# Eight row numbers fetched with one register load on SyncE

## The chip, the cores and the metric

The kernel runs on one core of a Trainium2 chip. The metric is the device time of one execution in microseconds (us); a profiled execution adds a trace with the start and length of each instruction.

## What is computed

One transformer block in float32 over 32 sequences of 128 tokens of width 128. First comes causal linear attention with 16 heads of 8 values on the layer-normed tokens, then a mixture of experts: each token goes to the two of eight experts that bid highest, and the two results are added to it. The second part, cut to what matters:

```python
x = x + attention(layernorm(x), ctx)                       # 4096 tokens
h = layernorm(x)
bids = sigmoid(h @ conf_w.T + conf_b) * wealth             # 8 experts
top_bids, selected = top_k(bids, 2)
w = softmax(top_bids)
ffn_e(h) = (silu(h @ gate_w[e].T) * (h @ up_w[e].T)) @ down_w[e].T   # 128 -> 512 -> 128
out = x + sum over the two selected e of  w_e * ffn_e(h)
```

## The kernel before

**Stages.** The attention runs over eight units of four sequences. While a unit's scores are worked on, the tokens of an earlier unit are routed: each token's row (its normed value in two float16 halves, its weight and its own number) is scattered twice into the DRAM table `by_expert`, sorted by expert. Then the experts run over 40 tiles of that table: tiles 0 to 27 and 36 to 38 are pairs (256 rows), tiles 28 to 35 and 39 are singles (128 rows). Which row a tile begins at depends on the data. VectorE works it out and leaves it in `row_at` in SBUF: tiles 0 to 15 in a first table, tiles 16 to 39 in a second one that is finished while the experts already run. The code is written out without loops; each engine runs its own list in order and meets the others at semaphores.

**A tile.** SyncE (SP) moves the tile's rows from `by_expert` into one of four buffers `xgT` by a transposing DMA, and the rows' weights and numbers into `row_meta` by a second one (`load_tile`, L446 to L464). TensorE does gate and up (`gate_up`, L1419 to L1421), then the down product of the tile before it (`down`, L1439 to L1441). Between the two stand, for each tile, ScalarE's silu (L820), VectorE's product `hid` (L1183), ScalarE's high half (L827), VectorE's low half (L1189, shown as `Kexp`, whose memory it uses). ScalarE evicts the result (L811), and GpSimd stores it by token with an indirect DMA (L639). At the end SP and VectorE bring both results of each token together.

**What SP does, in order.** For each tile `i`: `value_load` brings `row_at[i]` from SBUF into a register and has its bounds checked (L458); SP waits until tile `i - 4` has been read out of its buffer (`up_ps`, L460) and until the store of tile `i - 8` has landed (`y_stored`, L462); then come the transposing DMA (L463) and the `row_meta` DMA (L464). In front of tile 13 stand eight loads and eight DMAs that write padding rows (`pad`, L441 to L444). From tile 17 to tile 29 SP also copies the weights of the nine singles into place: `load_single` (L473 to L476), a load of a column number and two DMAs, behind tiles 17, 18, 20, 21, 23, 24, 26, 27 and 29. After tile 39 come four loads (L489), a wait for stores (L491) and the loads of the results (L493 to L497).

**The same on TensorE.** `load_cols` (L1444) already fetches several words with one call of the helper that the change uses: the columns of up to eight tiles and one more, at tiles 0, 8, 16, 24 and 36.

Of the kernel before, what the change touches and what calls it, by code (L numbers as in the profile page):

```python
# [22 lines left out]
def attention_moe_kernel(nc, x_tok, ctx_t, qk_pack, vo_pack, w_pack, out_tok):  # L23
    L, NB, D = x_tok.shape
    E, _, I3 = w_pack.shape
    I = I3 // 3
    H, HD = 16, D // 16
# [14 lines left out]
    REGION = NT + TT  # L42
# [17 lines left out]
    with ExitStack() as ctx:  # L60
        def sb(name, shape, dt=F32):
            return ctx.enter_context(nc.sbuf_tensor(name, shape, dt))
# [112 lines left out]
        row_at = sb("row_at", [1, TILES], I32)  # L175
# [175 lines left out]
        def tiles(engine, step, ahead=0):  # L351


            for i in range(TILES + ahead):
                step(i, i % 4)

        def size(i):

            return 1 if FIRST_PAIRS <= i < LAST or i == TILES - 1 else TB

        def blocks(i):

            return sum(size(j) for j in range(i))
# [5 lines left out]
        def single_tile(j):  # L369

            return FIRST_PAIRS + j if j < SINGLES - 1 else TILES - 1
# [5 lines left out]
        def stored_before(i):  # L377

            return 16 * sum(size(j) for j in range(i % 4, i, 4))

        def meta_free(i):

            return 16 * sum(size(j) for j in range(i % 4, i - METAS + 1, 4))

        def at_least(i, n):

            return not isinstance(i, int) or i >= n
# [21 lines left out]
        @block.sync  # L409
        def _(sp):  # L410
            def load_unit(u, par):

                if not (isinstance(u, int) and u < 2):
                    sp.wait_ge(x_loaded[par], 16 * ((u - par) // 2) if isinstance(u, int) else 16 * (u // 2))
                sp.dma_start(x_all[:, bass.ds(u * UB, UB), :], x_tok[:, bass.ds(u * UB, UB), :]).then_inc(x_loaded[par], 16)
                if not (isinstance(u, int) and u < 2):
                    sp.wait_ge(v_ps, 2 * (u - 1))
                    sp.wait_ge(k_ps, u - 1)
                sp.dma_start(cT[par][:], ctx_t[:, bass.ds(u * NCH, NCH), :]).then_inc(ctx_loaded[par], 16)

            def load_w(u, par):
                if not (isinstance(u, int) and u < 2):
                    sp.wait_ge(wlo_done, 3 * (u - 1))
                sp.dma_start(w_raw[par][:], w_pack[bass.ds(u, 1), :, :].rearrange("o p (m i) -> p (o m) i", m=3)).then_inc(w_loaded[par], 16)

            load_unit(0, 0)
            sp.dma_start(qk_s[:], qk_pack).then_inc(qk_loaded, 16)
            sp.dma_start(vo_s[:], vo_pack).then_inc(const_loaded, 16)
            load_w(0, 0)
            load_unit(1, 1)  # L430
            load_w(1, 1)
            for u in range(2, UNITS):
                load_unit(u, u % 2)
                load_w(u, u % 2)

            sp.wait_ge(const_made, N_MADE)
            pad_rows = pad_row[:].unsqueeze(1).to_broadcast([P, TB, ROW])
            sp.dma_start(by_expert[E * REGION:E * REGION + TT, :].rearrange("(s p) r -> p s r", s=TB), pad_rows).then_inc(padded, 16)

            def pad():  # L440
                sp.wait_ge(pad_at_done, 1)  # L441
                for e in range(E):
                    at = sp.value_load(pad_at[0:1, e:e + 1], min_val=e * REGION, max_val=e * REGION + NT)
                    sp.dma_start(by_expert[bass.ds(at, TT), :].rearrange("(s p) r -> p s r", s=TB), pad_rows).then_inc(padded, 16)  # L444

            def load_tile(i, k):  # L446
                if i == 0:
                    sp.wait_ge(full_table, FULL_TABLE)
                    for rows in dispatched:
                        sp.wait_ge(rows, 16 * UB * TOP * FULL_UNITS // 2)  # L450
                if i == FULL - 3:
                    pad()
                if i == FULL:
                    sp.wait_ge(padded, 16 * (E + 1))
                    sp.wait_ge(table, ROWS_AT)
                    for rows in dispatched:
                        sp.wait_ge(rows, 16 * NB * TOP // 2)
                at = sp.value_load(row_at[0:1, bass.ds(i, 1)], min_val=0, max_val=E * REGION)  # L458
                if at_least(i, 4):
                    sp.wait_ge(up_ps, blocks(i - 3))  # L460
                if at_least(i, METAS):
                    sp.wait_ge(y_stored[k], meta_free(i))  # L462
                sp.dma_start_transpose(xgT[:, k, :, 0:size(i) * P], by_expert_halves[bass.ds(at, size(i) * P), 0:2 * D]).then_inc(xgT_loaded[k], 16)  # L463
                sp.dma_start(row_meta[:, i % METAS, 0:size(i)], by_expert[bass.ds(at, size(i) * P), D:D + 2].rearrange("(s p) r -> p s r", s=size(i))).then_inc(meta_loaded[i % METAS], 16)  # L464

            SINGLE_AT = FULL + 1

            def load_single(j):

                if j == 0:  # L470
                    sp.wait_ge(table, TABLE)
                    sp.wait_ge(av_done, UB * UNITS)
                col = sp.value_load(cols_at[0:1, 1 + single_tile(j):2 + single_tile(j)], min_val=0, max_val=(E - 1) * 3 * I)  # L473
                held = single_w[j]
                sp.dma_start(held[:, 0:W1], w_hi[:, bass.ds(col, W1)]).then_inc(single_loaded[j], 16)
                sp.dma_start(held[:, W1:2 * W1], w_lo[:, bass.ds(col, W1)]).then_inc(single_loaded[j], 16)  # L476

            def load_step(i, k):
                load_tile(i, k)
                for j in range(SINGLES):  # L480
                    if i == SINGLE_AT + 3 * j // 2:
                        load_single(j)

            tiles(sp, load_step)


            back = by_token.rearrange("(u b t s) d -> u t b s d", u=UNITS, b=UB, s=TOP)
            sp.wait_ge(last_table, LAST_TABLE)
            stored_to = [sp.value_load(early_at[0:1, k:k + 1], min_val=stored_before(LAST + k), max_val=stored_before(TILES + k)) for k in range(4)]  # L489
            for k in range(4):  # L490
                sp.wait_ge(y_stored[k], stored_to[k])  # L491
            for u in range(EARLY):
                sp.dma_start(y_back[u], back[u]).then_inc(y_loaded[u], 16)  # L493
            for k in range(4):
                sp.wait_ge(y_stored[k], stored_before(TILES + k))
            for u in range(EARLY, UNITS):
                sp.dma_start(y_back[u], back[u]).then_inc(y_loaded[u], 16)  # L497
            for u in range(EARLY, UNITS):
                sp.wait_ge(out_done, DVE_OUTS.index(u) + 1)
                sp.dma_start(out_tok[:, bass.ds(u * UB, UB), :], x_all[:, bass.ds(u * UB, UB), :]).then_inc(stored, 16)  # L500
            sp.wait_ge(stored, 16 * UNITS)
# [731 lines left out]
        def _(pe):  # L1233
# [210 lines left out]
            def load_cols(i, n):  # L1444

                _, cols = nc.values_load_multi_w_load_instructions(
                    cols_at[0:1, bass.ds(i, n + 1)], engines=(mybir.EngineType.PE,), min_val=0, max_val=(E - 1) * 3 * I,
                    skip_runtime_bounds_check_because="the table holds min(column, (E - 1) * 3 * I)")
                return cols
# [76 lines left out]
```

## Time and profile before

| | us |
|---|---|
| three runs, median (lowest to highest) | 355.29 (355.17 to 357.32) |
| the profiled execution, its own time | 354.31 |
| its span, first to last instruction | 352.5 |
| TensorE busy in the span | 293.2 (83%) |
| VectorE, ScalarE, GpSimd busy | 274.2, 233.5, 195.8 |

The span is what the trace covers; 1.8 us of the execution's own time lie outside it. All stretches are told in us from the span's start. The attention fills the time up to about 160 us, the experts' tiles run from 174 to 335 us, and the rest brings the results together. In a chain of work, "SPq" is SP's list of instructions; "issue" is time in which the trace shows nothing that an engine waited for.

### The profile page before, as it was taken

What the parts mean: (1) busy time and instruction counts of PE and PEld (TensorE: products, weight loads), DVE (VectorE), ACT (ScalarE), POOL (GpSimd) and SP (SyncE); (2) the same over time, 40 slices, a digit from 0 to 9 for tenths busy, and PEclk for the clock granted to TensorE, in tenths of its full rate; (3) what the DMA queues carried; (4) which work ended last, traced back from release to release, by engine and by line L of the source; (5) the groups of instructions that cost most, each with busy time, mean ns of one, the idle gap of its engine ahead of it and who ended that gap; (6) DMA issues with size and microseconds to landing.
All of it is one profiled execution on the core that took longest, in us unless ns stands there. A gap on an engine that the chain in (4) does not pass through costs nothing.

```text
span 352.5 us, 12286 instructions
## 1 busy us (share of the span) xinstructions
PE 293.2 (83%) x4430; PEld 245.5 (70%) x4430; DVE 274.2 (78%) x759; ACT 233.5 (66%) x478; POOL 195.8 (56%) x275
## 2 busy tenths in 40 slices
PE   7769797969978897857999999999999799759900
PEld 5557584847565674646778989999999788659900
DVE  5888999999989999995866787986686565445673
ACT  3685978789596978823648677777777576445700
POOL 5401107776757767786377748777544445331481
PEclk9999999999899999975599999999999999998965
DMA  7413040605023140111243324565676585212687
GB/s 236 170 13 140 10 146 7 200 9 192 21 83 131 22 150 9 47 41 34 45 85 65 60 62 99 148 100 169 154 192 191 165 196 181 62 33 45 201 324 236
DMA packets 47722, 39.45 MB, mean 112 GB/s; under 512 B 32550, under 2 KB 39084, under 8 KB 47664
## 3 DMA queue, kind: packets, MB, share of 16 engines
q1 hardware_dynamic: 42480, 28.62, 29.3%
q0 software_dynamic: 4320, 8.47, 8.2%
q10 hardware_dynamic: 864, 1.57, 1.3%
q8 instruction: 38, 0.62, 0.8%
q14 instruction: 20, 0.16, 0.2%
HBM read 15.16 MB, written 12.21 MB: 78 GB/s over the span
## 4 chain that ended last, share of the span: by engine, by line
PE 36%; DVE 32%; issue 9%; SPq 7%; DMA 6%; ACT 6%; POOL 4%; POOLq 0%; ACTq 0%; DVEq 0%
DVE Pm L942 8%; PE bank L1419 4%; PE scores L1421 3%; PE scores L1420 3%; DVE w_lo L1004 3%; PE scores L1419 3%; PE bank L1420 3%; PE bank L1439 3%; PE bank L1421 3%; PE bank L1441 3%; PE bank L1440 3%; PE scores L1278 3%; DVE stats L866 2%; SPq L463 2%; DVE Vexp L914 2%
## 5 line engine op out<-in xcount | busy, mean ns | idle before, releaser
L639 POOL DMA_INDIRECT by_token<-y_sb,row_meta x71 | 72.2, 1016 | 64.7 <-ACT y_sb L811 47.6
L1183 DVE SCALAR_TENSOR_TENSOR hid<-scores,silu 128x512 f32<-128x512 f32 x71 | 48.4, 690 | 41.2 <-PE scores L1421 37.3
L551 POOL DMA_INDIRECT by_expert<-token_rows,rows_to x64 | 64.3, 1005 | 25.4 <-issue 17.9
L820 ACT ACTIVATE silu<-bank 128x512 f32<-128x512 f32 x71 | 42.0, 596 | 32.0 <-PE bank L1421 31.4
L827 ACT ACTIVATE hid_hi<-hid 128x512 f16<-128x512 f32 x71 | 44.4, 628 | 20.2 <-DVE hid L1183 20.1
L1278 PE MATMUL scores<-qT,Kexp 32*128 32x128 f32 (+1 forms) x1024 | 39.6, 292 | 21.8 <-DVE Pm L942 19.4
L1278 PEld LDWEIGHTS scores<-qT,Kexp 32*128 32x128 f32 x1024 | 34.9, 201 | 31.0 <-DVE Pm L942 27.3
L1189 DVE TENSOR_TENSOR Kexp<-hid,hid_hi 128x512 f16<-128x512 f32 x71 | 49.5, 707 | 9.0 <-ACT hid_hi L827 6.3
L942 DVE TENSOR_TENSOR Pm<-scores,causal 128x512 f32<-128x512 f32 x64 | 41.1, 683 | 3.9 <-ACT Pm L725 3.4
L1440 PE MATMUL bank<-w_lo,hid_hi 128*128 x248 | 43.1, 219 | 0.0
L1439 PE MATMUL bank<-w_hi,hid_hi 128*128 x248 | 43.1, 219 | 0.0
L1441 PE MATMUL bank<-w_hi,Kexp 128*128 x248 | 43.1, 219 | 0.0
L1419 PE MATMUL bank<-xgT,w_hi 128*128 128x256 f16 x124 | 34.6, 279 | 3.7 <-DMA xgT<-by_expert 2.1
L725 ACT ACTIVATE Pm<-scores 128x512 f32<-128x512 f32 x32 | 18.7, 586 | 26.3 <-PE scores L1278 26.3
L1420 PE MATMUL bank<-xgT,w_hi 128*128 128x256 f16 x124 | 34.5, 278 | 0.0
L1421 PE MATMUL bank<-xgT,w_lo 128*128 128x256 f16 x124 | 34.3, 277 | 0.0
L1419 PE MATMUL scores<-xgT,w_hi 128*128 128x256 f16 x124 | 34.1, 275 | 0.0
L1420 PE MATMUL scores<-xgT,w_hi 128*128 128x256 f16 x124 | 34.1, 275 | 0.0
L1421 PE MATMUL scores<-xgT,w_lo 128*128 128x256 f16 x124 | 34.1, 275 | 0.0
L1294 PE MATMUL bank<-Pm,Vexp 128*32 128x64 f32 (+1 forms) x1024 | 30.3, 264 | 1.4 <-DVE Pm L942 1.4
L1294 PEld LDWEIGHTS bank<-Pm,Vexp 128*32 128x32 f32 x1024 | 24.6, 117 | 6.8 <-issue 4.0
L518 POOL TENSOR_TENSOR nm<-zero,mv 128x4 f32<-128x4 f32 x16 | 3.2, 202 | 45.6 <-DVE mv L870 45.5
(305 smaller groups left out, 739.9 us busy)
## 6 DMA issues: line engine op xcount, KB each, us to landing
w_raw<-in_w_pack_dram SPq DMA_DIRECT2D x8, 768.0 KB
x_all<-in_x_tok_dram SPq DMA_DIRECT2D x8, 256.0 KB
cT<-in_ctx_t_dram SPq DMA_DIRECT2D x8, 256.0 KB
out_dram<-x_all ACTq DMA_DIRECT2D x6, 256.0 KB, 3.7
by_expert<-pad_row SPq DMA_DIRECT2D x9, 130.0 KB
by_token<-y_sb,row_meta POOLq DMA_INDIRECT x71
by_expert<-token_rows,rows_to POOLq DMA_INDIRECT x64
token_rows<-by_token SPq DMA_DIRECT2D x2, 512.0 KB, 9.7
```

Of the source, the lines that this page charges most:

```text
L551: pool.indirect_dma_start(by_expert, bass.IndirectOffsetOnAxis(ap=rows_to[u % 2][:, s, b:b + 1], axis=0), token_rows[u % 2][:, b, s, :], N ...
L639: pool.indirect_dma_start(by_token, bass.IndirectOffsetOnAxis(ap=row_number[:, i % METAS, s, 1:2], axis=0), y_sb[:, k, s, :], None, bounds ...
L942: dve.tensor_tensor(Pm[:, b % 2, :, at:at + CH].rearrange("p (r j) t -> p r j t", r=RG), score_groups[:, :, :, at:at + CH], causal[:].unsq ...
L1189: dve.tensor_tensor(hid_lo[:, k % 2, slot, :], hid[:, slot, :], hid_hi[:, k % 2, slot, :], ALU.subtract).then_inc(lo_done, 1)
L1278: ins = pe.matmul(scores4[:, r, j * SPAN + at:j * SPAN + at + n], Kexp[par][rows, c, 2 * j:2 * j + 2, :], qT[par][rows, c * CH:c * CH + n] ...
L1294: ins = pe.matmul(bank[6][32 * r:32 * r + 32, c * CH:c * CH + n], Vexp[par][:, c, 2 * r:2 * r + 2, :].rearrange("p g k -> p (g k)")[:, 16 ...
L1419: pe.matmul(ps, high, x_hi, start=(c == 0), stop=False, skip_group_check=True)
L1420: pe.matmul(ps, high, x_lo, start=False, stop=False, skip_group_check=True)
L1421: ins = pe.matmul(ps, low, x_hi, start=False, stop=True, skip_group_check=True)
L1439: pe.matmul(ps, hid_hi[:, k % 2, slot, h], high, start=(c == 0 and s == 0), stop=False, skip_group_check=True)
L1440: pe.matmul(ps, hid_hi[:, k % 2, slot, h], low, start=False, stop=False, skip_group_check=True)
L1441: ins = pe.matmul(ps, hid_lo[:, k % 2, slot, h], high, start=False, stop=(c == IC - 1), skip_group_check=True)
```

## The change

SP's list gets a helper `row_of(i)`. At tiles 0, 8, 16, 24 and 32 it loads eight words of `row_at` with one call into eight registers and keeps them; the other tiles take theirs from the registers that are held. The helper is told to leave the check of the bounds out. The waits in front of tile 0 and tile 16 still stand ahead of the loads, and nothing else differs.

```diff
+            AT_ONCE = 8
+            rows_held = []
+
+            def row_of(i):
+
+                if i % AT_ONCE == 0:
+                    _, held = nc.values_load_multi_w_load_instructions(
+                        row_at[0:1, bass.ds(i, AT_ONCE)], engines=(mybir.EngineType.SP,), min_val=0, max_val=E * REGION,
+                        skip_runtime_bounds_check_because="the tables hold rows of the experts' regions")
+                    rows_held[:] = held
+                return rows_held[i % AT_ONCE]
+
             def load_tile(i, k):
...
-                at = sp.value_load(row_at[0:1, bass.ds(i, 1)], min_val=0, max_val=E * REGION)
+                at = row_of(i)
                 if at_least(i, 4):
                     sp.wait_ge(up_ps, blocks(i - 3))
```

## Rows read from the trace of the kernel before

**Rows 1.** Waits on TensorE, 220 to 335 us: total, times, longest.
```profile
PE bank L1419 <- issue: 6.6, 5, 2.9
PE bank L1419 <- DMA xgT<-by_expert: 2.1, 2, 1.9
```

**Rows 2.** Waits of SP's list: first row 165 to 225 us, second 225 to 335.
```profile
SPq L463 <- PE scores L1421: 14.8, 9, 2.7
...
SPq L491 <- DMA by_token<-y_sb,row_meta: 1.1, 1, 1.1
```

**Rows 3.** Chain that ended last, pieces in order: start, length, what.
```profile
262.82 0.53 SPq L476
263.39 0.75 SPq L458
...
264.59 1.22 SPq L463
266.01 0.42 SPq L464
266.48 0.30 SPq L458
...
267.24 1.51 SPq L463
...
285.81 4.05 DMA xgT<-by_expert
...
338.56 4.27 DMA by_token<-y_sb,row_meta
```

**Rows 4.** Register loads, line L458 on SP and L1446 on TensorE: ns, first and last start.
```profile
L458 SPq TENSOR_LOAD <-row_at x40: 265/291/822, 166.9 to 322.1; - x40
L458 SPq FUSED_REGOPS  x40: 152/159/178, 167.4 to 322.4; - x40
L458 SPq SEQ_ASSERT  x40: 18/18/33, 167.6 to 322.6; - x40
...
L1446 PEldq TENSOR_LOAD <-cols_at x5: 341/852/1039, 172.6 to 318.3; - x5
```

**Rows 5.** Timeline of SP: the transposing DMAs of tiles 24, 31 and 35.
```profile
272.89 1.23 SPq L463 DMA_TRANSPOSE xgT<-by_expert  x1
...
301.13 1.19 SPq L463 DMA_TRANSPOSE xgT<-by_expert  x1
...
312.36 1.21 SPq L463 DMA_TRANSPOSE xgT<-by_expert  x1
```

**Rows 6.** Timeline of TensorE: first matmul of tiles 24, 29, 35, 37; idle before.
```profile
277.70 0.28 PE L1419 MATMUL bank<-xgT,w_hi 128*128 128x256 f16 x1 [1.87 <-DMA xgT<-by_expert]
...
296.90 0.22 PE L1419 MATMUL bank<-xgT,w_raw 128*128 128x128 f16 x1
...
316.86 0.21 PE L1419 MATMUL bank<-xgT,single_more 128*128 128x128 f16 x1 [2.90 <-issue]
...
323.78 0.27 PE L1419 MATMUL bank<-xgT,w_hi 128*128 128x256 f16 x1
```

**Rows 7.** Timeline, tile 31: gate/up's first and last matmul, then up to down's first.
```profile
303.93 0.22 PE L1419 MATMUL bank<-xgT,Pm 128*128 128x128 f16 x1 [0.47 <-issue]
...
305.21 0.22 PE L1421 MATMUL scores<-xgT,Pm 128*128 128x128 f16 x1
...
305.53 0.69 DVE L1183 SCALAR_TENSOR_TENSOR hid<-scores,silu 128x512 f32<-128x512 f32 x1 [0.56 <-PE scores L1421]
...
306.25 0.63 ACT L827 ACTIVATE hid_hi<-hid 128x512 f16<-128x512 f32 x1 [0.86 <-DVE hid L1183]
...
306.92 0.69 DVE L1189 TENSOR_TENSOR Kexp<-hid,hid_hi 128x512 f16<-128x512 f32 x1 [0.70 <-ACT hid_hi L827]
...
307.76 0.22 PE L1439 MATMUL bank<-Pm,hid_hi 128*128 128x128 f16 x1
```

**Rows 8.** Busy time by stretch: PE, PEld, DVE, ACT, POOL, granted clock, DMA, GB/s.
```profile
316.00:321.00 5.00, 4.14 (x41) 4.02 (x42) 1.04 (x2) 1.48 (x3) 0.74 (x1) 0.66 0.33 61
```

## The prediction, made before the changed kernel ran

> **What bounds the kernel now.** I began with the waits of TensorE over the experts' tiles. After 220 us it waits for one thing: the first gate matmul of a tile (L1419), 8.7 us in seven waits [rows 1]. Two of them are put down to the transposing DMA that fills `xgT`, five to nothing. The timeline shows that these are the same wait: tile 31's DMA begins on SP at 301.13 and the tile's first matmul follows at 303.93, 2.80 us later and after an idle stretch [rows 5, 7]; tile 24's takes 4.81 us and tile 35's 4.50 [rows 5, 6]. The reader is to see that a tile's matmuls follow its DMA at the distance that a DMA takes to land.
>
> So why does the DMA begin late? The waits of SP's own list answer it. Up to 225 us SP waits nine times, 14.8 us in all, for TensorE to free a buffer: there it is ahead. From 225 to 335 us its list shows one wait only, 1.1 us at L491 behind the last tile [rows 2]. In between it has no pause, and is slower than TensorE: its own instructions set the pace. The chain that ended last says the same: from 258.7 us on it runs through SP's list up to a transfer of `xgT` [rows 3]. What SP saves there is worth time; what it saves before tile 13 goes into waits that are there already.
>
> **What is removed.** Each tile had a load of one word (0.29 us in the median), one register operation for the bounds (0.16) and an assert (0.02) [rows 4]. With the pauses between instructions it is more, and the chain gives it whole: between the end of L464 (266.01 + 0.42 = 266.43) and the start of the next L463 (267.24) lie 0.81 us. What stays in it is the check of the semaphores and the address; the stretch from L463's end to L464 (264.59 + 1.22 = 265.81 to 266.01) holds an address too and is 0.20 us. I take 0.81 - 0.20 = 0.6 us a tile as removed. Behind a weight copy the load takes 0.75 us, not 0.30: from L476's end (263.35) to L463 (264.59) are 1.24 us, so 1.04 would go [rows 3]. That the extra 0.45 is really saved I can't tell: what holds the load may hold the next DMA as well. I count 0.6 everywhere; 1.04 is the upper end.
>
> **What is added.** Five loads of eight words. SP's trace has none, but TensorE's list has five of the same helper, one instruction each, of 341 to 1039 ns, median 852, and nothing behind them on that line [rows 4]. I take 0.85 us: a tile whose load fetches eight words gains 0.6 - 0.9 = -0.3 us with its pause. At worst (1.04) it is -0.5, at best (0.34) +0.2. Tiles 16, 24 and 32 lie in the stretch without pauses; tile 0's load stands ahead of TensorE's first tile and tile 8's in the stretch where SP waits anyway.
>
> The Trainium skill, in its page "Runtime: NRT & Kernel Launch", section "Instruction fetch mechanics", says that a load into registers costs about 200 ns for each register even in bulk. That speaks against the change: eight would be 1.6 us, and by that the tiles 16, 24 and 32 would lose 1.05 us each, so that SP's gain by tile 35 would be 12 - 3.15 = 8.85 us, which only just covers TensorE's waits, and not the 11 us worked out below. The trace of TensorE's list, where up to nine words took at most 1.04 us, does not agree.
>
> **SP's new advance against what TensorE waits.** Up to tile 24 SP gains 10 x 0.6 - 2 x 0.3 = 5.4 us, against a wait of 1.87 there; up to tile 35 it gains 20 x 0.6 - 3 x 0.3 = 11 us, against 8.7 us of waits in all. Both waits are covered, the long ones at tiles 24 and 35 with a margin, and the loss at worst (-0.5 at three tiles) takes 0.6 from it. The limit from the other side is the four buffers: tile `i`'s DMA has to wait until tile `i - 4` is read. With singles of about 2.4 us that still leaves it some 8 us ahead, and the slowest landing seen is 4.8 us. So the waits of rows 1 should go, all of them.
>
> **What is late next.** In the stretch of singles TensorE then meets its own chain through VectorE and ScalarE. For tile 31 gate and up end at 305.27 (the last matmul at 305.21 plus one step; 23 steps from 303.93 to 305.21 make 0.056 each). Then come `hid` at 305.53, the high half at 306.25, the low half at 306.92, and down's first matmul at 307.76: 2.49 us behind its tile's gate and up [rows 7]. In these 2.49 us TensorE has the down of the tile before and the gate and up of the next: 36 matmuls, 36 x 0.056 = 2.0 us. So a single costs 2.0 us if down never waits, and 2.5 if it waits every time. Down waits at every second tile by that alone (2.25), and ScalarE's eviction stands ahead of the next silu and adds to it; I take 2.4.
>
> **The sum.** From tile 29's first matmul (296.90) to tile 37's (323.78) are 26.9 us [rows 6]. After: seven singles of 2.4, then tile 36 with 24 gate/up matmuls of double width and 12 down matmuls, 24 x 0.11 + 12 x 0.056 = 3.3 us: 20.1 us. That is 6.8 less. The clock is in it: behind the idle stretch at tile 35 the granted clock was 0.66 in the mean, so partly at 1.2 GHz, where it would stay at 2.4 [rows 8]. The two waits put down to the DMA ahead of tile 29 give 2.1 more [rows 1]. Together 8.9 us. From tile 37 on everything hangs on TensorE's last tiles and the stores behind them, and moves forward as a whole: the gate of the first loads of results is a store that has to land, not SP [rows 2]. The profiled execution took 354.31 us, which gives 345.4; the runs' median is 355.29, 1 us above it, which gives 346.4. I name 345.9.
>
> Bounds: singles of 2.0 us make it 2.8 us more (342.6 from the profiled execution), singles of 2.5 us 0.7 less (347.1 from the median). Half of tile 35's wait may not be the transfer (its 4.50 us are 1.7 over tile 31's); if that part stays, with the lower clock behind it, 2.5 to 3.3 us of the gain go and it ends near 349.
>
> **The rivals.**
>
> *Part of SP's time comes back in the DMAs.* The load of 0.75 us behind a weight copy shows that SP can be held there by something that isn't the load. If a DMA that follows more closely takes longer by the load's 0.3 us, 0.3 a tile remains: by tile 35 some 20 x 0.3 - 3 x 0.6 = 4.2 us, half of the waits. Against it: L464 stands only 0.2 us behind L463 and takes 0.42 us [rows 3]. Gain 3.6 to 7 us: 348 to 351.5.
>
> *No gain.* The same with all 0.6 us: SP's pace is set by the DMAs, not by its instructions. L463 took 1.22 us with 1.24 us ahead of it and 1.51 with 0.81 [rows 3]. One pair is no law, but it is the direction that this rival wants, and 0.2 us closer it could go on. Against it: tile 31's took 1.19 us with no weight copy ahead of it [rows 5]. It, or eight registers that the program refills from copies, gives 354 to 355.
>
> *Slower.* SP ahead, its transfers crowd together with GpSimd's stores by token, and those land late. ScalarE waits at L809 for the store four tiles back, before it may evict. At 2.4 us a single that leaves 9.6 us; I allow 2 us from eviction to issue, and the slowest landing in the chain, at the end with the results' loads beside it, is 4.27 us [rows 3]: 6.3. It decides once a landing takes over 7.6 us. To end above the kernel before, the seven singles must take over 3.36 us each (296.90 to tile 36's begin, 26.9 - 3.3 = 23.6 over seven), so 13.4 us for the four, a landing of 11 us. At 15 us it would be 17/4 = 4.25 us each, 6.2 us longer than now: about 361.
>
> **How the numbers follow.** The forecast, 8 to 12 us off with all the waits gone, has a chance of 0.70; the part that comes back 0.15; no gain 0.11; slower 0.04. Its own range is 342.5 to 347.5. The range that should hold the time in 8 of 10 takes in most of the second case: 342.5 to 350.5. About 1%, 3.5 us, is what a measurement of this kernel can tell from no change. Faster by over that: 0.70 and nearly all of the second case, 0.84. Within it: 0.12. Slower: 0.04.
>
> **What the profile would show.** Right: no bounds operation and no assert at SP's line of the row number, five loads of at most 1.04 us; SP's list waiting for TensorE (`up_ps`) again, in the singles at the latest; no wait at L1419 above 0.5 us after 270 us; singles of 2.3 to 2.5 us with a short wait ahead of L1439 in place of L1419; a granted clock of 1.0 through 316 us of the old time. Wrong: L463 in the median well above 1.22 us with SP still free of waits (second and third case); ScalarE waiting for `by_token` stores (fourth); or the wait at tile 35 still there with its DMA long landed.

## The result and the profile after

The changed kernel takes 344.92 us in the median (343.64 to 347.26, ten runs) against 355.79 for the kernel before beside it; the ratio is 0.9766 with a 95% interval of 0.971 to 0.982. That is 8.3 us (6.3 to 10.3) off, where 8.9 were forecast. The ratio is that of the means of the fast runs: five of the ten of before lie over 1.5% above its fastest (350.10) and are left out, and with them in, the two medians are 10.9 us apart. The profiled execution took 346.42 us, its span is 344.6.

TensorE's waits, 220 to 335 us (what waited, for whom: total, times, longest), against [rows 1]:

```profile
PE bank L1451 <- DVE Kexp L1201: 1.7, 4, 1.0
PE bank L1431 <- issue: 0.9, 2, 0.5
```

The 8.7 us at gate's first matmul (L1419, now L1431) are down to 0.9, and no wait is put down to `xgT`. What is there now is what the forecast put next: down's first matmul (L1451) waits for the low half of its own tile. Of the 1.7 us, 1.0 stands behind tile 39's gate and up, where no other tile follows; the rest are three short waits in the singles.

SP's waits, first row 165 to 225 us, the rest 225 to 330, against [rows 2]:

```profile
SPq L475 <- PE scores L1433: 21.3, 9, 3.6
...
SPq L503 <- DMA by_token<-y_sb,row_meta: 3.1, 1, 3.1
SPq L475 <- PE scores L1433: 1.5, 2, 0.8
SPq L469 <- DMA by_expert<-token_rows,rows_to: 1.0, 1, 1.0
```

Up to 225 us SP waits 6.5 us longer for free buffers than before (14.8): that is where the loads saved ahead of the padding rows went. Behind it SP has pauses again.

SP's lines (L452 is the bulk load, L475 the transposing DMA) and TensorE's own bulk load: ns, smallest, median, largest, against [rows 4]:

```profile
L452 SPq TENSOR_LOAD <-row_at x5: 547/557/1577, 167.6 to 295.5; - x5
...
L475 SPq DMA_TRANSPOSE xgT<-by_expert x40: 1173/1214/2289, 168.4 to 312.2; - x40
...
DMA to landing us min/median/max: 2.4/3.4/5.7
...
L1458 PEldq TENSOR_LOAD <-cols_at x5: 340/1041/1421, 173.2 to 311.2; - x5
```

The bounds operation and the assert are gone, and a bulk load takes 0.56 us. Timeline of SP (tile 24's transposing DMA, and the first load of results) and of TensorE (first matmul of tiles 24, 29, 35, 37), against [rows 5, 6]:

```profile
266.54 1.22 SPq L475 DMA_TRANSPOSE xgT<-by_expert  x1
...
319.49 0.38 SPq L505 DMA_DIRECT2D cT<-by_token  x1
```

```profile
277.66 0.28 PE L1431 MATMUL bank<-xgT,w_hi 128*128 128x256 f16 x1 [0.33 <-issue]
...
296.19 0.22 PE L1431 MATMUL bank<-xgT,w_raw 128*128 128x128 f16 x1
...
309.65 0.22 PE L1431 MATMUL bank<-xgT,single_more 128*128 128x128 f16 x1
...
315.08 0.27 PE L1431 MATMUL bank<-xgT,w_hi 128*128 128x256 f16 x1
```

Tile 24's DMA now begins 11.1 us ahead of its matmuls, not 4.8. From tile 29 to tile 37 it is 18.9 us, not 26.9. The granted clock (seventh column of figures, behind five engines' busy time) is full through the singles; [rows 8] had 0.66 behind tile 35's wait:

```profile
294.00:311.00 17.00, 16.32 (x283) 15.65 (x279) 10.19 (x15) 11.17 (x25) 8.84 (x9) 1.00 0.35 63
311.00:316.00 5.00, 5.00 (x60) 4.48 (x58) 3.36 (x5) 3.21 (x8) 1.97 (x2) 1.00 0.27 48
```

In the chain that ended last SP's share fell from 7% to 1%; but a second profile of the kernel before (e5) has 1% as well, so the share by itself says little.

### The profile page after: what moved, and what is told of

The parts are those of the page before. It is cut to its first block, busy times and chain, and to the rows that moved or that the text cites. A ratio compares the mean times of both kernels' runs of the same rounds, so it can differ in the third digit from the quotient of the medians.

```text
span 344.6 us, 12171 instructions
## 1 busy us (share of the span) xinstructions
PE 291.0 (84%) x4430; PEld 243.8 (71%) x4430; DVE 274.3 (80%) x759; ACT 233.2 (68%) x478; POOL 196.0 (57%) x275
## 4 chain that ended last, share of the span: by engine, by line
PE 42%; DVE 33%; issue 7%; ACT 7%; DMA 5%; POOL 4%; SPq 1%; POOLq 0%; DVEq 0%; ACTq 0%
DVE Pm L954 8%; PE bank L1451 4%; PE bank L1431 4%; PE bank L1453 4%; PE bank L1452 4%; PE scores L1433 4%; PE scores L1431 4%; PE bank L1432 4%; PE scores L1432 4%; PE bank L1433 4%; DVE w_lo L1016 3%; PE scores L1290 3%; DVE stats L878 3%; DVE Vexp L926 2%; DMA x_all<-in_x_tok_dram 2%
## 5 line engine op out<-in xcount | busy, mean ns | idle before, releaser
L1195 DVE SCALAR_TENSOR_TENSOR hid<-scores,silu 128x512 f32<-128x512 f32 x71 | 48.4, 690 | 31.9 <-PE scores L1433 27.3
L832 ACT ACTIVATE silu<-bank 128x512 f32<-128x512 f32 x71 | 42.0, 596 | 23.3 <-PE bank L1433 20.5
L1453 PE MATMUL bank<-w_hi,Kexp 128*128 x248 | 43.1, 219 | 0.0
L1451 PE MATMUL bank<-w_hi,hid_hi 128*128 x248 | 43.1, 219 | 0.0
L1431 PE MATMUL bank<-xgT,w_hi 128*128 128x256 f16 x124 | 34.3, 277 | 2.9 <-DVE hid L1195 1.7
L1433 PE MATMUL bank<-xgT,w_lo 128*128 128x256 f16 x124 | 34.2, 276 | 0.0
L1431 PE MATMUL scores<-xgT,w_hi 128*128 128x256 f16 x124 | 34.1, 275 | 0.0
L1433 PE MATMUL scores<-xgT,w_lo 128*128 128x256 f16 x124 | 34.1, 275 | 0.0
L1306 PE MATMUL bank<-Pm,Vexp 128*32 128x64 f32 (+1 forms) x1024 | 31.0, 267 | 1.4 <-DVE Pm L954 1.4
L1306 PEld LDWEIGHTS bank<-Pm,Vexp 128*32 128x32 f32 x1024 | 25.1, 119 | 7.6 <-issue 4.7
```

Source lines behind the costliest of these rows:

```text
L1306: ins = pe.matmul(bank[6][32 * r:32 * r + 32, c * CH:c * CH + n], Vexp[par][:, c, 2 * r:2 * r + 2, :].rearrange("p g k -> p (g k)")[:, 16 ...
L1431: pe.matmul(ps, high, x_hi, start=(c == 0), stop=False, skip_group_check=True)
L1433: ins = pe.matmul(ps, low, x_hi, start=False, stop=True, skip_group_check=True)
L1451: pe.matmul(ps, hid_hi[:, k % 2, slot, h], high, start=(c == 0 and s == 0), stop=False, skip_group_check=True)
L1453: ins = pe.matmul(ps, hid_lo[:, k % 2, slot, h], high, start=False, stop=(c == IC - 1), skip_group_check=True)
```

## The experiments

Two theories stood against each other at first. **A**: between tile 13 and tile 39 SP's list has no pause, so what it saves there comes back as time, whichever instruction it is. **B**: a register load holds the DMA that uses it, so each load is worth its time where it stands. The third and fourth run led to a sharper form of A, which the later ones test.

All runs in one table, in us. The stretches are taken from the timelines: TensorE's first matmul of tile 23, of 29, of 37, then SP's first load of results, then the end of the span. The last column is their sum, from tile 23 to the end, added up before rounding. What lies ahead of tile 23 differs from one profiled execution to the next without any edit there (270.1 to 274.5 us), so profiles are compared by this sum and times by the ratio.

| kernel | ratio to before (95%) | 23 to 29 | 29 to 37 | 37 to results' load | to the end | sum |
|---|---|---|---|---|---|---|
| before, first profile | | 25.2 | 26.9 | 4.4 | 24.3 | 80.8 |
| before, second profile (e5) | | 23.3 | 25.2 | 4.6 | 24.5 | 77.5 |
| changed | 0.9766 (0.971 to 0.982) | 23.0 | 18.9 | 4.4 | 25.1 | 71.4 |
| e1, bulk for tiles 0 to 15 | 0.9993 (0.996 to 1.003) | 23.1 | 23.3 | 7.0 | 25.3 | 78.7 |
| e2, bulk for tiles 16 to 39 | 0.9767 (0.972 to 0.981) | 22.5 | 18.9 | 4.7 | 25.6 | 71.7 |
| e3, one word, no check | 0.9821 (0.978 to 0.987) | 22.6 | 20.9 | 4.8 | 25.2 | 73.5 |
| e4, columns in bulk only | 0.9931 (0.989 to 0.997) | 23.4 | 23.7 | 7.1 | 24.8 | 78.9 |
| e6, a load put back | 1.0031 (0.998 to 1.008) | | | | | |
| e7, all in bulk | 0.9745 (0.969 to 0.980) | 23.0 | 18.9 | 4.3 | 24.6 | 70.8 |
| e8, four at a time | one run, 343.34 us | 22.8 | 19.0 | 4.2 | 24.7 | 70.7 |
| e9, loads behind tile 39 | 0.9833 (0.979 to 0.988) | 23.1 | 18.9 | 7.2 | 25.3 | 74.4 |
| e10, e4 and two loads fewer at the end | 0.9933 (0.990 to 0.997) | 22.5 | 23.0 | 6.0 | 25.1 | 76.5 |

**Where the loads stand (e1, e2).**

```diff
                 if i % AT_ONCE == 0:          # e1: bulk for tiles below 16
+                if i >= FULL:
+                    return sp.value_load(row_at[0:1, bass.ds(i, 1)], min_val=0, max_val=E * REGION)
...
+                if i < FULL:                  # e2: bulk from tile 16 on
+                    return sp.value_load(row_at[0:1, bass.ds(i, 1)], min_val=0, max_val=E * REGION)
```

> Rows held from bulk loads for tiles 0 to 15 only; tiles 16 to 39 load one word each with the check, as before. Theory (SP's time counts only where its list has no pause, that is after the padding rows): the time of the kernel before within 1%, and TensorE's stretch from tile 23's first matmul to tile 37's stays at about 52 us (271.7 to 323.8 before; 41.9 in the changed kernel). SP gains 0.6 us at tiles 13 to 15 only, 1.8 us, which may take up to that from the first wait at tile 24. Rival (each load that goes is worth its time wherever it stands): 14 of 35 loads, so 40% of the gain, 3 to 4 us faster.

> Rows held from bulk loads for tiles 16 to 39 only; tiles 0 to 15 as before. Theory: nearly the whole gain, ratio about 0.977 as the changed kernel, stretch from tile 23 to tile 37 about 42 us; SP lacks only the 1.8 us of tiles 13 to 15, and its advance at tile 24 is 3.6 us against a wait of 1.9. Rival (worth its time wherever it stands): 60% of the gain, 5 us, ratio 0.986.

Of the 40 loads, e1 puts sixteen into bulk and gains nothing (0.9993); e2 puts twenty-four into bulk and gains all (0.9767). B, by which the gain splits by number, is out. But e1's profile was not what A had said: TensorE's waits there (gate's first matmul is L1433, down's L1453) are smaller than in [rows 1], and its stretch from tile 23 to 37 is 46.4 us, not 52.

```profile
PE bank L1433 <- issue: 4.8, 5, 1.7
PE bank L1453 <- DVE Kexp L1203: 1.5, 3, 1.0
PE bank L1433 <- DMA xgT<-by_expert: 0.3, 1, 0.3
```

The time was given back behind tile 37. Timelines of TensorE and of SP in e1:

```profile
320.09 0.27 PE L1433 MATMUL bank<-xgT,w_hi 128*128 128x256 f16 x1
...
327.13 0.39 SPq L507 DMA_DIRECT2D cT<-by_token  x1
```

SP comes to its first load of results 7.0 us behind tile 37's first matmul, where it is 4.4 in both kernels' profiles above (in the kernel before it stands as follows, and tile 37 in [rows 6]). So a second thing hangs on SP's list.

```profile
328.13 0.37 SPq L493 DMA_DIRECT2D cT<-by_token  x1
```

**Which instruction (e3, e4).**

```diff
-            AT_ONCE = 8                       # e3: the same helper, one word for each tile
+            AT_ONCE = 1
```

```diff
+                if j == 0:                    # e4: the kernel before, and in load_single
+                    _, held_cols = nc.values_load_multi_w_load_instructions(
+                        cols_at[0:1, bass.ds(1 + single_tile(0), SINGLES - 1)], engines=(mybir.EngineType.SP,), ...)
...
-                col = sp.value_load(cols_at[0:1, 1 + single_tile(j):2 + single_tile(j)], ...)
+                col = cols_held[j]            # j = 8 as before
```

> Each tile still loads its one word in front of its DMA, by the same helper, but without the bounds operation and the assert: SP saves about 0.28 us a tile (0.16 + 0.02 + pauses) in place of 0.6. Theory (SP's time is what counts, whatever instruction it is): part of the gain, about 5 to 6 us, with the waits at tiles 24 to 28 gone and those in the singles left in part, above all about 2.4 us at tile 35; stretch from tile 23 to tile 37 about 46 us. Rival (the register load in front of the DMA is what holds it, the check is free): 0 to 1 us, stretch 51 to 52 us.

> The kernel before, with the rows loaded one by one, but the column numbers of eight singles' weights fetched by one bulk load ahead of the first weight copy. SP saves about 0.55 us at each of the eight weight copies behind the first, 4 us between tiles 18 and 30, at other instructions than the change does. Theory (SP's time is what counts, whatever instruction it is): about 5 us faster, ratio 0.986, the waits up to tile 28 gone, those in the singles left in part; stretch from tile 23 to tile 37 about 47 us. Rival (only a load directly ahead of a tile's own DMA counts): no change, 52 us.

Without the check alone, 40 loads still in place, 6.4 us of the gain are there (1.8% of 355): three quarters. The waits of TensorE in e3:

```profile
PE bank L1431 <- issue: 2.3, 4, 1.3
PE bank L1451 <- DVE Kexp L1201: 1.3, 2, 1.0
```

Its stretch from tile 23 to 37 is 43.5 us, shorter than the 46 forecast. That rules out the rival by which the load ahead of the DMA is what holds it: all 40 loads are still there. Where SP's list has no pause, a step from one single's load to the next takes 2.6 us in the kernel before, 2.3 here and 2.0 in the changed kernel, so less than half of SP's saving brings most of the gain. The rest only adds to an advance that is enough.

e4 was to save SP 4 us at other instructions. TensorE's stretch came out as forecast (47.1 us for 47), the time did not: 2.4 us (0.9 to 3.9) where 5 were expected. SP's list was not 4 us shorter. From tile 17's transposing DMA to tile 30's, the stretch with the weight copies, it took 56.8 us, and 56.1 in e10, which loads the columns the same way; the two profiles of the kernel before have 58.6 and 57.5. So 0.7 to 2.5 us were saved, and the time came off by about as much. As in e1, the first load of results stands late behind tile 37:

```profile
317.16 0.27 PE L1428 MATMUL bank<-xgT,w_hi 128*128 128x256 f16 x1
...
324.27 0.37 SPq L502 DMA_DIRECT2D cT<-by_token  x1
```

**The kernel before once more (e5).** No edit.

> The kernel before, profiled a second time, nothing changed. Theory (SP's list sets the end twice: by the tiles' rows that TensorE waits for, and by the loads of the results, which stand in the same list behind the last tile): the waits of TensorE may fall otherwise, but from SP's DMA for tile 13 to its first load of results it is again 99 to 101 us, and where TensorE's stretch from tile 23 to 37 is shorter, the stretch from tile 37 to the end is longer by as much (52.1 + 28.7 in the first profile). Rival (the waits of TensorE alone make the time): the end follows tile 37 by 28.7 us whatever the stretch.

```profile
PE bank L1419 <- issue: 6.8, 8, 2.3
...
SPq L491 <- DMA by_token<-y_sb,row_meta: 0.7, 1, 0.7
```

TensorE waits 6.8 us at gate's first matmul, where the first profile had 8.7 in two rows. Tile 35's long wait is there again, and the low clock behind it (0.53 in the mean, so nearly all at 1.2 GHz); smaller are the waits at tile 24 (0.6 us for 1.9) and tile 30 (1.0 for 2.2). The stretch from tile 23 to 37 is 48.5 us.

```profile
314.07 0.22 PE L1419 MATMUL bank<-xgT,single_more 128*128 128x128 f16 x1 [2.34 <-issue]
...
314.00:317.00 3.00, 2.93 (x29) 2.96 (x30) 0.21 (x1) 0.60 (x1) 0.52 (x1) 0.53 0.35 68
```

The expectation that the end gives this back did not hold: the load of results still came 4.6 us behind tile 37. What did hold nearly is SP's own time: from tile 13's DMA to the first load of results 100.6 us in the first profile and 98.5 here, 98.9 in e1 and 98.6 in e4, against 91.7 in the changed kernel. In the kernel before, SP waits 0.7 to 1.1 us for the store at L491; in e1 and e4 it does not wait there. So SP's list and TensorE's last tiles come to this point almost together, and what brings TensorE forward without shortening SP's list leaves the loads of results late.

**SP's time put back (e6).**

```diff
+                sp.value_load(row_at[0:1, bass.ds(i, 1)], min_val=0, max_val=E * REGION)   # not used
                 return rows_held[i % AT_ONCE]
```

> The changed kernel, and in front of each tile's DMAs one load of one word with its check whose value isn't used: SP gets back 0.6 us a tile and keeps the five bulk loads. Theory (SP's time is what counts): the time of the kernel before within 1% or up to 2 us above it, and from SP's DMA for tile 13 to its first load of results 100 us or more (91.7 in the changed kernel). Rival (something else in the change makes the gain, such as the registers held): it stays 6 to 8 us faster than before.

Ratio 1.0031 (0.998 to 1.008): the gain is gone whole, though the rows still come from held registers. The profiled execution took 358.5 us, longer than the median of 357.75, so its stretches are left out of the table; from SP's DMA for tile 13 to its first load of results it took 103.9 us there, where 100 or more had been expected.

**What is left to gain on SP (e7, e8).**

```diff
+                _, pads = nc.values_load_multi_w_load_instructions(pad_at[0:1, 0:E], ...)   # e7: with e4's columns
-            AT_ONCE = 8                       # e8
+            AT_ONCE = 4
```

> The changed kernel, with the eight padding rows' numbers and the columns of eight singles' weights fetched by one bulk load each as well: SP is freed of a further 4 us before tile 13 and 4 us between tiles 18 and 30. Theory (in the changed kernel SP no longer sets the pace): the same time as the changed kernel within 1%, ratio 0.977, stretch from tile 29 to tile 37 again 18.9 us, and SP waits more for TensorE. Rival (SP still sets the pace somewhere): 2 to 6 us faster than the changed kernel.

> The changed kernel with four row numbers at a time, ten bulk loads. A look at their price: eight words took 0.55 us and one word 0.29, so in a straight line 0.04 us a word and 0.40 us for four; 0.8 if each register cost 0.2 us; the load at tile 24 or 28, right behind a weight copy, longer (1.58 us with eight words). Theory: TensorE's stretch from tile 29 to tile 37 stays at 18.9 us, since SP keeps an advance of some 10 us; the time is that of the changed kernel within 2 us.

e7 was to free SP of 8 us more and takes the time of the changed kernel (0.9745 against 0.9766, intervals that overlap nearly whole). SP's DMA for tile 13 stands 4.5 us sooner (223.28 for 227.75). Part of what SP saved shows as waits: at its buffers (L478) and ahead of tile 16 (L472), where the changed kernel had 1.5 and 1.0. From tile 13 to the loads of results SP waits 9.8 us in all, against 5.6.

```profile
SPq L478 <- PE scores L1445: 4.5, 6, 1.7
...
SPq L472 <- DMA by_expert<-token_rows,rows_to: 2.3, 1, 2.3
```

e8 shows the price of a load of four words, hardly above that of one, and leaves the stretches as they were:

```profile
L452 SPq TENSOR_LOAD <-row_at x10: 301/356/872, 165.7 to 301.7; - x10
```

No version here is clearly ahead of the changed kernel.

**SP's time behind the last tile by itself (e9, e10).**

```diff
+            for k in range(12):               # e9: the changed kernel, behind tile 39
+                sp.value_load(row_at[0:1, bass.ds(k, 1)], min_val=0, max_val=E * REGION)    # not used
             sp.wait_ge(last_table, LAST_TABLE)
```

```diff
-            stored_to = [sp.value_load(early_at[0:1, k:k + 1], ...) for k in range(4)]      # e10: e4, and
+            stored_to = [sp.value_load(early_at[0:1, k:k + 1], ...) for k in (0, 3)]
+            stored_to = [stored_to[0]] * 3 + [stored_to[1]]
```

> The changed kernel with twelve loads of one word with their check, whose values aren't used, behind tile 39 and ahead of the loads of the results: SP gets 12 x 0.55 = 6.6 us back, all behind the last tile, so that no tile's rows come later. Theory (SP's list sets the end a second time, by the first load of results): SP had 3.1 us of wait there, which take up part; the first load of results comes 7 to 8 us behind tile 37's first matmul (4.4 in the changed kernel) and the end 2.5 to 4 us later, with TensorE's stretches as in the changed kernel (18.9 from tile 29 to 37). Rival (only the tiles' rows count, the results' loads are hidden behind TensorE's last tiles and the last stores): the time of the changed kernel, ratio 0.977.

> The kernel before with the columns of eight singles' weights in one bulk load, as in the run of the columns alone, and two of the four loads of store counts ahead of the results' loads left out (three of the four counts are the same): SP saves 1.1 us more, all behind the last tile. Theory: in the run of the columns alone SP came to the first load of results 7.1 us behind tile 37's first matmul and was what it waited for; here 6.0 us behind, and the end 1 us sooner, ratio about 0.990, with TensorE's stretches as there (23.4 and 23.7 us). Rival: ratio 0.993 as there, the loads hidden.

e9 leaves every tile's rows as early as in the changed kernel and TensorE's stretches at 23.1 and 18.9 us. The load of results comes 7.2 us behind tile 37:

```profile
313.53 0.27 PE L1433 MATMUL bank<-xgT,w_hi 128*128 128x256 f16 x1
...
320.74 0.38 SPq L507 DMA_DIRECT2D cT<-by_token  x1
```

The sum is 3.1 us longer than the changed kernel's, the ratio 0.9833 against 0.9766, 2.4 us; the intervals overlap, so the times alone do not settle it. Of 6.6 us put in, about 3 went into the wait at L503. So the profile shows a second way in which SP's list sets the end, but not the way that I had expected: the end does not wait for the first load of results. The chain that ended last runs through GpSimd's last store to the loads of the last two results, in the changed kernel (first two rows) as in e9 (last two):

```profile
329.86 4.66 DMA by_token<-y_sb,row_meta
...
334.59 4.75 DMA w_hi<-by_token
...
328.52 6.08 DMA by_token<-y_sb,row_meta
...
334.68 4.25 DMA w_hi<-by_token
```

That store is issued 14.8 us behind tile 37's first matmul in the one and 15.0 in the other, but takes 4.7 and 6.1 us to land. The other profiles divide in the same way: 4.2 to 5.1 us where the first load of results comes 4.2 to 4.8 us behind tile 37, and 5.4 to 5.8 us where it comes 6.0 to 7.1 behind. That the late loads, still under way beside the store, are what delays it is read from this pattern; no run moved the store alone. It makes 1.4 of the 3.0 us by which e9's end stands later behind tile 37; most of the rest falls behind the landing of the last results and was not followed up.

In e10 the load of results stands 6.0 us behind tile 37, as worked out (e4: 7.1):

```profile
319.88 0.27 PE L1429 MATMUL bank<-xgT,w_hi 128*128 128x256 f16 x1
...
325.84 0.37 SPq L503 DMA_DIRECT2D cT<-by_token  x1
```

In time it is the same as e4 (0.9933 and 0.9931): 1 us is below what these runs resolve, and e10 by itself shows the shift in the profile only.

## Why the prediction was right, point by point

- **SP sets the pace behind the padding rows.** Right. e1 and e2 show the place, e3 and e6 that it is SP's time: 0.3 us a tile fewer bring 6.4 us, 0.6 put back take all of it away.
- **0.6 us a tile removed.** Right within what can be seen: in the changed kernel SP's time from tile 13's DMA to the first load of results is 91.7 us, with 5.6 us of waits at L469, L475 and L503 in it, against 98.5 to 100.6 with 0.7 to 1.1. Without the waits that is 86.1 against 97.8 to 99.5, 12 to 13 us less; 23 tiles at 0.6 less three bulk loads at 0.3 make 12.9.
- **A bulk load costs 0.85 us.** Too high: 0.56 in the median, but 1.58 for the one behind a weight copy (tile 24), above the 1.04 that was put down as the most. The sum did not hang on it.
- **The 0.45 us that a load takes longer behind a weight copy.** Left open, and it went both ways: without the load, most of the transposing DMAs behind a weight copy take 1.4 to 2.1 us, where [rows 3, 5] have 1.2. Over tiles 13 to 39 the transposing DMAs take 38.0 us in all, 33.7 in the kernel before. So some 4 us came back in the DMAs, as the first rival wanted, about as much as eight times 0.45 us, which the sum had left out. TensorE's waits went all the same.

```profile
258.15 1.41 SPq L475 DMA_TRANSPOSE xgT<-by_expert  x1
...
281.50 1.59 SPq L475 DMA_TRANSPOSE xgT<-by_expert  x1
...
288.91 1.60 SPq L475 DMA_TRANSPOSE xgT<-by_expert  x1
```

- **The waits for `xgT` go, all of them.** Right but for 0.9 us. Ahead of tile 29 the gain was 2.2 us (25.2 to 23.0) where 2.1 were put down, though against the second profile of before (23.3) it is only 0.3. What is left are 0.33 us at tile 24 and 0.54 at tile 16; TensorE's own bulk load of columns stands ahead of both in its list. That this load is the cause is read from its place and was not tried.
- **What is late next: 2.4 us a single.** Mis-sized by a little. From tile 29 (296.19) to tile 36 the changed kernel takes 15.6 us, 2.23 each: the 2.25 that the chain of 2.49 us through VectorE and ScalarE gives by itself, with down waiting at every second tile. ScalarE's eviction, for which the forecast added 0.15, does not show. So 29 to 37 is 18.9 us, 8.0 off the first profile of before and 6.3 off the second, where 6.8 were forecast.
- **From tile 37 on everything moves as a whole, and the gate is a store, not SP.** Right in the outcome, and incomplete as a reason. In the profile that I read, SP waited 1.1 us for the store ahead of the first load of results, because TensorE had been held up by the same list. e1, e4 and e9 show what happens when TensorE is ahead and SP is not: up to 2.8 us more between tile 37 and that load, and an end that stands 31.9 to 32.5 us behind tile 37, for 28.7 to 29.5 in both kernels. The chain goes through the late landing of the last store and not through that load. The change frees SP for both.
- **The sum.** From tile 23 to the end the changed profile is 9.4 us shorter than the first profile of before and 6.1 shorter than the second; the measured 8.3 lie between. One profile of before was 3.3 us away from the other in this stretch, as much as the largest term in the forecast's bounds. That 8.9 came within 0.6 us of 8.3 is therefore partly luck: the mechanism was right, but a sum read off one profile does not carry that precision.
- **The rivals.** "Part comes back": seen in the DMAs, some 4 us, without effect on TensorE's waits. "No gain": out by the ratio. "Slower", by stores that land late in front of ScalarE: ScalarE's list shows no wait for a store by token from 220 to 335 us, and the time lies on the other side. (Its 23.6 us over seven singles are 3.37 each, not 3.36, which changes nothing.)
- **The Trainium skill's 200 ns for each register** (page "Runtime: NRT & Kernel Launch", section "Instruction fetch mechanics"): the runs do not agree for words in SBUF. One word took 0.29 us, four 0.36 and eight 0.56 in the medians. Only the 1.58 us of the eight words behind a weight copy come near it, and there one word took 0.75 [rows 3].

## What to carry to other kernels

When the waits of an issuing engine's list are empty over a stretch, add up everything in that list, the register loads and the checks of their bounds too: here 0.6 us of such bookkeeping a tile cost 8 us. Saving stops paying as soon as the list has a pause again, and a list that serves two consumers, here the tiles' rows and the loads of the results, must be freed for both, or the gain at the first is given back at the second, as in e1. One profile can put a gate on the wrong side by a microsecond; a second profile of the unchanged kernel tells how firm its waits are.

## What the runs showed of the hardware that I had not expected

- On SP, a register load of four words costs little more than one (0.36 against 0.29 us in the median) and of eight about twice as much (0.56), but right behind a weight copy the load of eight took 1.58 us and that of one 0.75 [rows 3].
- A helper's check of one register's bounds, an operation of 0.16 us and an assert of 0.02 with the pauses around them, was worth 6.4 us in e3, where 40 of them went, 27 from the stretch in which SP's list has no pause.
- The distance from a transposing DMA's issue to its landing runs from 2.4 to 5.7 us in the changed kernel, so an advance of 3 us is not always enough to hide it; this kernel has 11.1 us at tile 24 and 6.4 at tile 35.
- GpSimd's last store by token took 4.2 to 5.1 us to land where the loads of the results came early, and 5.4 to 6.1 where they came late.
